# Node numbers of the one-hot comparison kept in PSUM instead of SBUF

**Profile.** One profiled execution on the slowest core, in us unless ns is written; L12 is line 12 of the kernel. 1 busy time (PEld: TensorE's weight loads), 2 busy tenths in 40 slices (PEclk: granted clock), 3 DMA queues, 4 the chain that ended last, 5 costly groups with the idle time before them and its releaser, 6 DMA issues.

```text
span 2090.3 us, 64985 instructions
## 1 busy us (share of the span) xinstructions
PE 1905.4 (91%) x20469; PEld 1821.7 (87%) x20469; DVE 1900.7 (91%) x5701; ACT 1540.0 (74%) x3797; POOL 1498.7 (72%) x1583
## 2 busy tenths in 40 slices
PE   7589999999999999999999999999999999999996
PEld 5588888889999898889898888888898898989895
DVE  8589999999999999999999999999999999999994
ACT  4367777777777777777777777777777777777773
POOL 1477777777777777777777777777777777777770
PEclk9899999999999999999999999999999999999997
DMA  6534344333444444444444444444444433333331
GB/s 198 168 112 118 114 120 120 121 120 121 121 121 121 121 121 120 121 121 120 121 121 121 120 121 121 121 120 121 120 121 120 120 121 120 121 121 121 120 97 13
DMA packets 156133, 250.93 MB, mean 120 GB/s; under 512 B 51776, under 2 KB 116416, under 8 KB 156096
## 3 DMA queue, kind: packets, MB, share of 16 engines
q1 hardware_dynamic: 105920, 147.62, 23.0%
q0 software_dynamic: 50176, 102.86, 17.2%
HBM read 236.51 MB, written 13.83 MB: 120 GB/s over the span
## 4 chain that ended last, share of the span: by engine, by line
POOL 70%; issue 24%; DVE 2%; DMA 1%; PE 1%; POOLq 0%; ACT 0%; SPq 0%; DVEq 0%; ACTq 0%
POOL gx L455 70%; DMA px<-x_in 1%; PE pag L539 1%; DVE pf L824 0%; DVE pst L839 0%; DMA gx<-xl_tab,edg 0%; DMA xl_tab<-pf 0%; DVE msg L1036 0%; PE pag L613 0%; DVE pmv L835 0%; POOLq L311 0%; POOLq L451 0%; PE pz L492 0%; POOLq L271 0%; PE pz L516 0%
## 5 line engine op out<-in xcount | busy, mean ns | idle before, releaser
L455 POOL DMA_INDIRECT gx<-xl_tab,edg x1568 | 1491.0, 951 | 541.9 <-issue 541.9
L516 PE MATMUL pz<-w_e,ea 128*128 128x128 f32 x3136 | 560.9, 284 | 42.5 <-DMA gx<-xl_tab,edg 39.7
L516 PEld LDWEIGHTS pz<-w_e,ea 128*128 128x128 f32 x3136 | 444.3, 193 | 63.3 <-issue 62.1
L665 ACT ACTIVATE zr<-pz 128x512 f32<-128x512 f32 x448 | 242.1, 540 | 215.4 <-DVE pz L859 119.0
L718 ACT ACTIVATE m<-m 128x1792 f32<-128x1792 bf16 x112 | 399.1, 3563 | 0.0
L539 PE MATMUL pag<-msg,m 128*128 128x136 f32 x3136 | 387.7, 282 | 2.2 <-DVE msg L1036 2.2
L539 PEld LDWEIGHTS pag<-msg,m 128*128 128x128 f32 x3136 | 375.9, 192 | 2.4 <-DVE msg L1036 2.4
L518 PE MATMUL pz<-gx,ident 128*128 128x128 f32 x1792 | 348.0, 276 | 0.0
L525 PE MATMUL pz<-xrw,mt 128*128 128x128 bf16 x4704 | 338.0, 220 | 0.0
L865 DVE SCALAR_TENSOR_TENSOR zl<-pz,zr 128x512 f32<-128x512 f32 x448 | 274.9, 614 | 57.7 <-ACT zr L665 57.5
L525 PEld LDWEIGHTS pz<-xrw,mt 128*128 128x128 bf16 x4704 | 303.4, 99 | 5.5
(11 more groups left out here) (150 smaller groups left out, 2963.5 us busy)
## 6 DMA issues: line engine op xcount, KB each, us to landing
ea<-ea_t_in SPq DMA_DIRECT2D x112, 896.0 KB
gx<-xl_tab,edg POOLq DMA_INDIRECT x1568
xq<-x_in SPq DMA_DIRECT2D x112, 64.0 KB
xw<-x_in SPq DMA_DIRECT2D x112, 64.0 KB
out_rows<-ob SPq DMA_DIRECT2D x112, 64.0 KB
px<-x_in SPq DMA_DIRECT2D x33, 192.0 KB, 2.4
xl_tab<-pf SPq DMA_DIRECT2D x33, 192.0 KB, 2.2
drow<-dst_row_in SPq DMA_DIRECT2D x112, 56.0 KB
```

Source lines behind the costliest of these rows:

```text
L455: pool.indirect_dma_start(out=gx[:, j, c, :], out_offset=None, in_=xl_tab, in_offset=bass.IndirectOffsetOnAxis(ap=edg[:, j, 0, c:c + 1], a ...
L516: pe.matmul(pz[:, q % 2, k], ea[:, (j - 1) % 2, (c0 + k) * P:(c0 + k + 1) * P], w_e[:], start=k == 0, stop=False)
L665: nc.scalar.activation(zr[:, c0:c0 + n], pz[:, q % 2, 0:n], ACT.Relu).then_inc(a_relu, 1)
```

**Timings so far.**

| what | value |
|---|---|
| time, median of 3 runs | 2087.2 us |
| profiled execution, its own time | 2092.07 us |
| its span | 2090.3 us |
| TensorE busy | 1905.4 us (91%) |
| VectorE (DVE) busy | 1900.7 us (91%) |
| ScalarE (ACT) busy | 1540.0 us (74%) |
| GpSimd (POOL) busy | 1498.7 us (72%) |
| share of POOL's gathers in the chain that ended last | 70%, and 24% issue |

**Reference program.**

```python
xl = (h @ lin_l_w.T + lin_l_b).reshape(n, h_heads, c)      # h = layer norm of x
xr = (h @ lin_r_w.T + lin_r_b).reshape(n, h_heads, c)
e = (edge_attr @ lin_edge_w.T).reshape(-1, h_heads, c)
z = jax.nn.leaky_relu(xl[src] + xr[dst] + e, NEG_SLOPE)
logits = jnp.einsum('ehc,hc->eh', z, att)
m = jax.lax.stop_gradient(jax.ops.segment_max(logits, dst, num_segments=n))
num = jnp.exp(logits - m[dst])
den = jax.ops.segment_sum(num, dst, num_segments=n)
msg = xl[src] * (num / den[dst])[..., None]
attn_out = jax.ops.segment_sum(msg, dst, num_segments=n).reshape(n, d) + attn_bias
x = x + attn_out
x = x + jax.nn.relu(layer_norm(x, ln2_w) @ fc_w.T) @ proj_w.T
```

**Modification.** The tile `node_no` in SBUF (128 x 128 x 16, bfloat16, written once by GpSimd) is dropped. The numbers 0 to 127 are copied once, as float32, into a free part of the PSUM bank `pdx`, beside the attention weights and the exponentials, and each comparison reads them from there, broadcast over the 14 columns. Operations, element counts and the output of the comparison are otherwise the same. Only the constant counts of the setup change with it.

```diff
--- before.py
+++ after.py
@@ -82,7 +82,6 @@
         tri = sb("tri", [P, P])
         iota_p = sb("iota_p", [P, 1])
         iota_w = sb("iota_w", [P, WT])
-        node_no = sb("node_no", [P, P, CW], BF16)
         w_lr = sb("w_lr", [P, 2 * D])
         b_lr = sb("b_lr", [P, 2 * D])
         w_e = sb("w_e", [P, D])
@@ -179,7 +178,7 @@
         pnd = ps("pnd", [P, 512])
 
         pdx = ps("pdx", [P, 512])
-        att_ps, exp_ps = pdx[:, 0:D], pdx[:, 256:256 + CH * H]
+        att_ps, node_ps, exp_ps = pdx[:, 0:D], pdx[:, D:D + P], pdx[:, 256:256 + CH * H]
         ch_lt, ch_vt = pch[:, 0:P], pch[:, P:P + CH * H]
 
         ch_sh = pch[:, 0:CH * 2 * H].rearrange("p (c k) -> p c k", k=2 * H)
@@ -432,13 +431,11 @@
             nc.gpsimd.affine_select(out=ident[:], in_=ones[:], compare_op=ALU.is_equal, fill=0.0, base=0,
                                     pattern=[[1, P]], channel_multiplier=-1).then_inc(consts, 1)
 
-            nc.gpsimd.iota(node_no[:], pattern=[[1, P], [0, CW]], base=0, channel_multiplier=0,
-                           allow_small_or_imprecise_dtypes=True).then_inc(consts, 1)
             nc.gpsimd.memset(accs[:], 0.0).then_inc(consts, 1)
             nc.gpsimd.memset(sel[:], 0.0).then_inc(consts, 1)
             nc.gpsimd.memset(runf[:], 0.0).then_inc(consts, 1)
             nc.gpsimd.memset(vs[:], 0.0).then_inc(consts, 1)
-            pool.wait_ge(consts, 10)
+            pool.wait_ge(consts, 9)
             nc.gpsimd.memset(accs[:, :, AW + H:AW + H + 1], 1.0).then_inc(consts, 1)
 
 
@@ -502,7 +499,7 @@
 
             batches(p_step, pe, 3)
             pe.wait_ge(scaled, 2)
-            pe.wait_ge(consts, 11)
+            pe.wait_ge(consts, 10)
 
             def z_start(w, j, r, q):
 
@@ -652,7 +649,7 @@
                     nc.scalar.activation(pht[:, s], p_bank[s][:, 0:NB * P], ACT.Copy).then_inc(p_ht, 1)
 
             batches(xl_step, act, 3)
-            act.wait_ge(consts, 11)
+            act.wait_ge(consts, 10)
 
             def relu(w, q):
                 c0, n = GROUPS[q]
@@ -846,11 +843,12 @@
                         item_count()
 
             batches(xl_step, dve, 4)
-            dve.wait_ge(consts, 11)
+            dve.wait_ge(consts, 10)
             V.tensor_copy(ident16[:], ident[:]).then_inc(scaled, 1)
             dve.wait_ge(w_loaded, 16 * LOADS)
             V.tensor_scalar(w_fc[:], w_fc[:], ln2[:], None, ALU.mult).then_inc(scaled, 1)
             link(V.tensor_scalar(att_ps, att_b[:], 1.0 - SLOPE, None, ALU.mult))
+            link(V.tensor_copy(node_ps, iota_w[:, 0:P]))
 
             def add_xl(w, j, q):
 
@@ -916,8 +914,8 @@
                     times_att(w, 1)
                 if p:
                     dve.wait_ge(a_dl, done(w, 0))
-                    V.tensor_tensor(m16[:, j], dl[:, n].unsqueeze(1).broadcast_to([P, P, CW]), node_no[:],
-                                    ALU.is_equal).then_inc(v_m, 1)
+                    V.tensor_tensor(m16[:, j, :, 0:CH], dl[:, n, 0:CH].unsqueeze(1).broadcast_to([P, P, CH]),
+                                    node_ps.unsqueeze(2).broadcast_to([P, P, CH]), ALU.is_equal).then_inc(v_m, 1)
                 if c:
                     dve.wait_ge(pe_agg, done(w, 3))
                     dve.wait_ge(v_tmp, done(w, 3))
```

**After the run.** New time over old: 1.0216, so slower.

The changed kernel takes 2131.18 us (median of 4 runs, 2130.79 to 2133.67) against 2087.26 us for the kernel before (4 runs, 2086.47 to 2088.24): a ratio of 1.0216, 95% interval 1.0204 to 1.0228. It is 43.9 us slower, 0.39 us for each of the 112 items.

The account below looks back on a forecast made before the run. GpSimd's gathers bound the kernel before (17.6 us an item), VectorE afterwards: 17.6 - 0.30 + 0.92 = about 18.2 us. The extra 0.62 us for 112 items, about 70 us, gave 2157 us, between 2125 and 2182.

Parts of the forecast that it names:

- the comparison would go from 1.08 to 2.0 us: VectorE's comparison in each item, with one operand float32 in PSUM: 1084 ns would become 2.0 us, like the message product.
- the gathers set the pace before: Between table stage and tail, GpSimd's 14 gathers, 951 ns each with 305 ns between two, take an item's 17.6 us.
- VectorE would set it afterwards: In the item loop, VectorE's own round grows to about 18.2 us, longer than the gathers' 17.6, and becomes the pace.
- the two waits for ScalarE: VectorE's idle 0.51 us before the leaky step and 0.31 us before the residue of xr; both move with the delay.
- the slack: VectorE's wait for TensorE before the in-place sums, paced by the gathers: 0.30 us per item, the only idle time eaten.
- The price: Added time of VectorE's slower comparison: 0.92 us more for each item.
- the sum: Net loss per item in the loop: 17.6 - 0.30 + 0.92 against 17.6, so 0.62 us, about 70 us for 112 items.
- The other side: Rival: all 0.92 us fits VectorE's 1.2 us idle, gathers keep the pace, 2083 us; chances within 0.2% 0.10, faster 0.05.
- The gift: Part of the other side: gathers no longer held up beside the fast comparison give a few us back.

**Why the prediction was right, and where it was off.**

The measured time is 43.9 us above the kernel before; 70 us were predicted, with a range from 2125 to 2182 us, so the 2131.18 us lie near its lower end. The main cause of the loss: the comparison now takes 2017 ns in place of 1084, because its second input is no longer bfloat16 read with step 1. Either half of that is enough, as two runs in SBUF show: bfloat16 numbers broadcast took 2018 ns, float32 numbers written out took 2019 ns. That costs 0.83 us an item, and it came out as 0.39 us because 0.45 us had been slack, time by which the gathers held back the rest.

- That the comparison would go from 1.08 to 2.0 us, read from the message product with the same count of elements, was right: 2017 ns. Which property of the new operand costs it, the prediction left open.
- That the gathers set the pace before (14 in 17.6 us an item) was right. With two of the fourteen left out the kernel before went from 2092.66 to 2042.20 us. Its items lay 17.53 us apart.
- That VectorE would set it afterwards was right. The same cut in the changed kernel brought nothing (ratio 1.0205 with 12 gathers, 1.0216 with 14), and the chain of work that ended last went from 70% gathers to 66% VectorE.
- That the two waits for ScalarE would move along with the delay was right: 57.7 and 35.1 us before, 57.0 and 34.5 us after.
- The term that was mis-sized is the slack, "Per item it idles 0.30 us before the in-place sums", taken as all that can be eaten. With two gathers left out it measures 0.45 us (the 50.5 us gained, over 112 items). The idle column starts counting only when the overlap of two neighbouring instructions is used up, 0.08 us on VectorE. From start to start, in one item, the wait before the first in-place sum was 0.34 us, not 0.26, and another of 0.12 us lay before `vs`, of which 0.04 us was idle.
- The price was close, 0.92 us forecast against 0.87 from start to start in that item, and 0.83 us as the distance of the two kernels with 12 gathers. By the runs the sum is 0.83 - 0.45 = 0.38 us an item, not 0.92 - 0.30 = 0.62: 0.15 us of the miss lie in the slack and 0.09 us in the price, and both made the forecast too high. The kernel before with 12 gathers drops out of the 0.38 us, so what the runs add is the size of the slack and of the price, not their difference.
- The other side, a slower comparison that fits wholly into 1.2 us of idle time, did not come: of 1.12 us an item in the idle column, 0.82 us were answers of ScalarE to VectorE's own work, and they stayed. The gift that it expected from gathers no longer held up by the comparison is there but small: in the kernel before, seven of 1,568 gathers took 1.58 to 1.82 us, all in the first 300 us, some 5 us too much in all, and in the changed kernel none took over 1.14 us. The mean is 951 ns in both, and as the gathers no longer set the pace, nothing came of it.

What the prediction did not see is what the place in PSUM saves. The same float32 numbers, broadcast from SBUF, cost the same 2018 ns on VectorE, but the kernel took 2194.82 us, 4.95% above the kernel before in place of 2.16%. With both inputs in SBUF, one gather of each item takes about 1.9 us in place of 0.94, and the gathers, not VectorE, set a pace of 18.43 us. With one input in PSUM no gather is held so, and the pace is VectorE's 17.91 us. So on the slow form the place is a gain of 2.7% (1.0495 over 1.0216, each against the kernel before); the slow form is the loss.

Whether PSUM read with bfloat16 and step 1 would have kept the 1.08 us was not tried: written out over 14 columns the numbers need 3,584 bytes a partition, and the tile `pdx` has 2,048.

**What to carry to other kernels.**

Before an operand is moved, look at what makes its instruction fast: a two-input VectorE instruction in its fast form (here 1084 ns in place of 2018) loses it when one input becomes float32 or gets step 0 along the innermost dimension, and the saved memory is then paid in time. Where two engines are near the pace, measure the slack from start to start of instructions and not from the idle column, or take work away from the engine that sets the pace and see how far the time falls. And where GpSimd issues the gathers, a long VectorE instruction with both inputs in SBUF can cost more than its own duration; one input in PSUM takes that part away.

**What the runs showed of the hardware.**

- A gather that GpSimd starts during a 2.02 us VectorE instruction with two SBUF inputs takes 1.7 to 2.2 us in place of 0.94. Between 300 and 1900 us that befell 87 gathers, about one an item, in each of the three kernels with the slow comparison in SBUF, whatever the type or step. Each of these gathers ends 0.80 to 0.83 us after the VectorE instruction. One that had started before the instruction is not slowed, and does not slow it.
- The fast comparison of 1.08 us with two SBUF inputs holds gathers as well, but the kernel before seldom shows it: its gathers keep a fixed place beside the comparison, and between 300 and 1900 us those that started during it did so in its last 0.31 us, where none of 1,278 took over 1.13 us. In the first 300 us, seven took 1.58 to 1.82 us. With 12 gathers an item, where their starts slide against the comparison, 12 of 1,120 between 300 and 1900 us took 1.6 to 1.9 us; these started in its first 0.3 us.
- For 1,792 elements a partition, the comparison took 2018 ns with bfloat16 broadcast along the innermost dimension, 2019 ns with float32 written out, both in SBUF, and 2017 ns with float32 broadcast from PSUM, against 1084 ns with both inputs bfloat16 at step 1, the other input being repeated along an outer dimension in all four.
